# One tile in 40 is stored row by row, from two queues

### What is the reference?

```python
qkv = x @ qkv_w + qkv_b                      # q, k: 4 heads x 8; v: 4 heads x 16
qe = q[s] * scale + (edge_attr @ q_rpe_w + q_rpe_b)
ke = k[t] + (edge_attr @ k_rpe_w + k_rpe_b)
ve = v[t] + (edge_attr @ v_rpe_w + v_rpe_b)
compat = einsum('ehd,ehd->eh', qe, ke)
attn = softmax of compat over the edges of each node s
out = segment_sum(ve * attn, s)
x = layernorm(x + out)
```

### What does the change do?

The body becomes 40 units with a single in units 0, 10, 20 and 30 (of four tiles each: one tile in 40), and the first two singles, those of units 0 and 10, are left out. That makes 78 singles where there were 50. Each single's rows are split: 80 are stored from ScalarE's queue (eight in each of ten units) and 48 from SyncE's (12 in each of four pairs). There are four `held` buffers in place of two. `FETCH` moves from 7 pairs after the single to 8, ScalarE's first rows from 9 units after it to 10, and SyncE's rows begin 10 pairs after it. The unrolled units ahead of the loop go from 32 to 80.

```diff
-BODY = 32
-APART = BODY // 2
-SINGLE = (0, APART)
-N_SINGLE = 2 * (NCH // BODY)
-BY_ACT, BY_SP = 128, 0
+BODY = 40
+SINGLE = (0, 10, 20, 30)
+FIRST_SINGLE = 2
+SINGLE_UNITS = [BODY * b + first for b in range(NCH // BODY) for i, first in enumerate(SINGLE) if len(SINGLE) * b + i >= FIRST_SINGLE]
+BY_ACT, BY_SP = 80, 48
 ACT_ROWS = 8
-SP_ROWS = 16
-STAGE, FETCH, SP_FROM = 6, 7, 8
-ACT_FROM = 9
+SP_ROWS = 12
+STAGE, FETCH, SP_FROM = 6, 8, 10
+ACT_FROM = 10
+WINDOWS = 4
 ROW_BYTES = ROW * 4
-assert NCH % BODY == NU and APART % NU == 0 and BY_ACT + BY_SP == P
-assert BY_ACT // ACT_ROWS <= APART and BY_SP // SP_ROWS <= APART // PU
+assert NCH % BODY == NU and BODY % NU == 0 and BY_ACT + BY_SP == P and BY_ACT % ACT_ROWS == 0 and BY_SP % SP_ROWS == 0
...
-        held = [sb(f"held{i}", [P, ROW]) for i in range(2)]
+        held = [sb(f"held{i}", [P, ROW]) for i in range(len(SINGLE))]
...
-        UNROLLED = max(BODY, 4 * NU)
+        UNROLLED = 2 * BODY
...
-        def single_in(k, it, size, back):
-
-            for i, first in enumerate((0, size // 2)):
-                if (first + back) % size == k:
-                    body = it - (first + back) // size
-                    n = 2 * body + i
-                    if isinstance(n, int) and not 0 <= n < N_SINGLE:
+        def single_in(k, it, per_step, back):
+
+
+            size = BODY // per_step
+            for i, first in enumerate(SINGLE):
+                at = first // per_step + back
+                if at % size == k:
+                    body = it - at // size
+                    if isinstance(body, int) and BODY * body + first not in SINGLE_UNITS:
                         return None
...
-            def stage(i, n, body):
+            def stage(i, n, unit, earlier):
                 sp.wait_ge(offset_made, n + 1)
                 sp.sem_inc(sp_passed, 1)
-                sp.wait_ge(totalled, APART * n + 1)
+                sp.wait_ge(totalled, unit + 1)
                 sp.sem_inc(sp_passed, 1)
-                if not (isinstance(body, int) and body < 1):
-                    rows_landed(sp, i, body)
-                sp.dma_start(held[i][:, :], recs[0][:, CT - 1, 0:ROW]).then_inc(staged, 16)
+                if not (isinstance(earlier, int) and earlier < 1):
+                    sp.wait_ge(act_rows_out[i], 16 * BY_ACT * earlier)
+                    sp.sem_inc(sp_passed, 1)
+                    sp.wait_ge(sp_rows_out[i], 16 * BY_SP * earlier)
+                sp.dma_start(held[i][:, :], recs[SINGLE[i] % NU][:, CT - 1, 0:ROW]).then_inc(staged, 16)
                 sp.dma_start(offset_dram[i].rearrange("(p a) -> p a", a=1), offset[i][:, :]).then_inc(staged, 16)
 
             def fetch(i, n):
                 sp.wait_ge(staged, 32 * n + 32)
                 sp.dma_start(offset_row[i][:, :], row_of(offset_dram[i])).then_inc(rowed, 16)
 
-            def rows_out(i, n, k):
-                if k == 0:
+            def rows_out(i, n, part):
...
             def singles(k, it):
-                for k_out in range(BY_SP // SP_ROWS):
-                    found = single_in(k, it, APART, SP_FROM + k_out)
+                for part in range(BY_SP // SP_ROWS):
+                    found = single_in(k, it, PU, SP_FROM + part)
                     if found:
-                        rows_out(found[0], found[1], k_out)
-                found = single_in(k, it, APART, STAGE)
+                        rows_out(*found[0:2], part)
+                found = single_in(k, it, PU, STAGE)
                 if found:
                     stage(*found)
-                found = single_in(k, it, APART, FETCH)
+                found = single_in(k, it, PU, FETCH)
                 if found:
                     fetch(*found[0:2])
...
-                    found = single_in(k, it, BODY, ACT_FROM + part)
+                    found = single_in(k, it, 1, ACT_FROM + part)
```

More of the change, by code:

```diff
@@ L559, in sort_stage @@
         qk = [sb(f"qk{i}", [P, CT, DH]) for i in range(NS)]
-        held = [sb(f"held{i}", [P, ROW]) for i in range(2)]
+        held = [sb(f"held{i}", [P, ROW]) for i in range(len(SINGLE))]
         thirteen = sb("thirteen", [P, 1], I32)
-        offset = [sb(f"offset{i}", [P, 1], I32) for i in range(2)]
-        offset_row = [sb(f"offset_row{i}", [1, P], I32) for i in range(2)]
-        offset_dram = nc.dram_tensor("offset_dram", (2, P), I32, kind="Internal").ap()
+        offset = [sb(f"offset{i}", [P, 1], I32) for i in range(len(SINGLE))]
+        offset_row = [sb(f"offset_row{i}", [1, P], I32) for i in range(len(SINGLE))]
+        offset_dram = nc.dram_tensor("offset_dram", (len(SINGLE), P), I32, kind="Internal").ap()
         rec_bytes = rec_dram.rearrange("r f -> (r f)").unsqueeze(0).bitcast(U8)
@@ L597, in sort_stage @@
             sem(n) for n in ("scaled_13", "offset_made", "staged", "rowed", "act_passed", "sp_passed"))
-        act_rows_out = [[sem(f"act_rows_out{i}{k}") for k in range(2)] for i in range(2)]
-        sp_rows_out = [[sem(f"sp_rows_out{i}{k}") for k in range(2)] for i in range(2)]
+        act_rows_out = [sem(f"act_rows_out{i}") for i in range(len(SINGLE))]
+        sp_rows_out = [sem(f"sp_rows_out{i}") for i in range(len(SINGLE))]
         LOADS = {False: 16 * 3, True: 16 * 2}
@@ L603, in sort_stage @@
         PART = NB // PARTS
-        sent = [sum(u * CT + m < REAL_TILES for u in range(c, NCH, NU) for m in range(CT)) - (N_SINGLE if c == 0 else 0) for c in range(NU)]
+        sent = [sum(u * CT + m < REAL_TILES for u in range(c, NCH, NU) for m in range(CT)) - sum(u % NU == c for u in SINGLE_UNITS) for c in range(NU)]
         UNITS = {False: 0, True: NCH}
@@ L627, in pair_steps @@
             with eng.Fori(UNROLLED // BODY, NCH // BODY) as it:
-                for k in range(APART):
-                    step(APART * it + k, k % NPS, TURNS * it + k // NPS, k, it)
+                for k in range(BODY // PU):
+                    step(BODY // PU * it + k, k % NPS, TURNS * it + k // NPS, k, it)
             for q in range(NP - NPS, NP):
@@ L634, in in_body @@
             return (at % size, at // size) if it is None else (k, it)
-        def single_in(k, it, size, back):
-            for i, first in enumerate((0, size // 2)):
-                if (first + back) % size == k:
-                    body = it - (first + back) // size
-                    n = 2 * body + i
-                    if isinstance(n, int) and not 0 <= n < N_SINGLE:
+        def single_in(k, it, per_step, back):
[5 more added lines that the diff above has]
+                    if isinstance(body, int) and BODY * body + first not in SINGLE_UNITS:
                         return None
-                    return i, n, body
+                    return i, len(SINGLE) * body + (i - FIRST_SINGLE), BODY * body + first, body - (i < FIRST_SINGLE)
             return None
[L647 to L650, removed]
         def all_rows_landed(eng):
-            for i in range(2):
-                rows_landed(eng, i, N_SINGLE // 2)
+            for i, first in enumerate(SINGLE):
+                singles = sum(u % BODY == first for u in SINGLE_UNITS)
+                eng.wait_ge(act_rows_out[i], 16 * BY_ACT * singles)
+                eng.wait_ge(sp_rows_out[i], 16 * BY_SP * singles)
         def row_out(eng, at, row, i, landed):
@@ L658, in row_out @@
             eng.dma_start(rec_bytes[0:1, bass.ds(at, ROW_BYTES)],
-                          held[i][row:row + 1, :].bitcast(U8)).then_inc(landed[row % 2], 16)
+                          held[i][row:row + 1, :].bitcast(U8)).then_inc(landed, 16)
         def pair_of(j, turn):
@@ L691, in load_loop @@
                 sp.dma_start(dst_i[:, :], dst_tiles).then_inc(dst_in, 16)
-            windows = [sp.alloc_register(f"window{general}{k}") for k in range(APART)]
+            windows = [sp.alloc_register(f"window{general}{k}") for k in range(WINDOWS)]
             rows = [sp.alloc_register(f"sp_row{general}{k}") for k in range(SP_ROWS)]
-            def stage(i, n, body):
+            def stage(i, n, unit, earlier):
                 sp.wait_ge(offset_made, n + 1)
                 sp.sem_inc(sp_passed, 1)
-                sp.wait_ge(totalled, APART * n + 1)
+                sp.wait_ge(totalled, unit + 1)
                 sp.sem_inc(sp_passed, 1)
-                if not (isinstance(body, int) and body < 1):
-                    rows_landed(sp, i, body)
-                sp.dma_start(held[i][:, :], recs[0][:, CT - 1, 0:ROW]).then_inc(staged, 16)
+                if not (isinstance(earlier, int) and earlier < 1):
[3 more added lines that the diff above has]
+                sp.dma_start(held[i][:, :], recs[SINGLE[i] % NU][:, CT - 1, 0:ROW]).then_inc(staged, 16)
                 sp.dma_start(offset_dram[i].rearrange("(p a) -> p a", a=1), offset[i][:, :]).then_inc(staged, 16)
@@ L707, in fetch @@
                 sp.dma_start(offset_row[i][:, :], row_of(offset_dram[i])).then_inc(rowed, 16)
-            def rows_out(i, n, k):
-                if k == 0:
+            def rows_out(i, n, part):
```

(41 more changed lines are left out.)

### What did one profiled run look like?

One profiled execution on the slowest core, in us unless ns is written; L12 is line 12 of the kernel. 1 busy time (PEld: TensorE's weight loads), 2 busy tenths in 40 slices (PEclk: granted clock), 3 DMA queues, 4 the chain that ended last, 5 costly groups with the idle time before them and its releaser, 6 DMA issues. The chain is left out here.

```text
span 4741.4 us, 99348 instructions
## 1 busy us (share of the span) xinstructions
PE 3922.8 (83%) x18881; PEld 3525.4 (74%) x18881; DVE 3956.2 (83%) x17378; ACT 2852.3 (60%) x5384; POOL 3504.5 (74%) x3616
## 2 busy tenths in 40 slices
PE   7788888788888887888888888888888888679987
PEld 6787777777777777777777777777777777557765
DVE  7898888788878887888888888888888888679998
ACT  3566666566666665666666666666666666435556
POOL 1677777777777777777777777777777777768887
PEclk6555555555555555555555555555555555589999
DMA  7544444334444443434444444444343444689997
GB/s 196 145 142 138 132 133 140 128 134 134 134 134 134 134 134 127 141 127 138 130 134 134 134 134 133 134 132 134 128 139 130 133 134 135 130 350 385 365 351 257
DMA packets 345350, 765.93 MB, mean 162 GB/s; under 512 B 165682, under 2 KB 223987, under 8 KB 331695
## 3 DMA queue, kind: packets, MB, share of 16 engines
q1 hardware_dynamic: 210105, 387.89, 26.6%
q0 software_dynamic: 121920, 370.75, 22.2%
q10 hardware_dynamic: 12800, 2.69, 0.4%
HBM read 570.57 MB, written 187.77 MB: 160 GB/s over the span
## 5 line engine op out<-in xcount | busy, mean ns | idle before, releaser
L784 POOL DMA_INDIRECT rec_dram<-recs,place_i x3173 | 3043.1, 959 | 1001.7 <-issue 932.9
L971 PE MATMUL ps_feat<-w_in,edge_in 83*128 83x128 f32 x6464 | 1613.1, 431 | 262.5 <-ACT recs L994 252.0
L971 PEld LDWEIGHTS ps_feat<-w_in,edge_in 83*128 83x128 f32 x6464 | 1451.2, 329 | 305.9 <-ACT recs L994 209.1
L953 PE MATMUL ps_look<-free_rec,lo_hotT 128*128 128x98 f32 x6464 | 1610.1, 431 | 3.5 <-ACT lo_hotT L1016 2.7
L826 DVE SCALAR_TENSOR_TENSOR matches<-ids_b,digit,ps_const 128x128 bf16<-128x128 int16 (+3 forms) x3232 | 1568.2, 539 | 0.0
L953 PEld LDWEIGHTS ps_look<-free_rec,lo_hotT 128*128 128x128 f32 x6464 | 1473.9, 333 | 4.0 <-ACT lo_hotT L1016 2.9
L994 ACT ACTIVATE recs<-ps_feat 128x512 f32<-128x512 f32 x808 | 482.4, 597 | 579.9 <-DMA rec_dram<-recs,place_i 334.5
L943 PE MATMUL ps_cnt<-hi_hot,lo_hot 128*128 128x98 bf16 x3232 | 410.7, 278 | 414.6 <-ACT free_rec L1067 357.2
L943 PEld LDWEIGHTS ps_cnt<-hi_hot,lo_hot 128*128 128x128 bf16 x3232 | 240.9, 128 | 646.8 <-ACT free_rec L1067 584.1
L836 DVE CUSTOM_DVE_ANT_0 picked<-hi_hot,ps_look 128x98 f32<-128x98 bf16 x3232 | 628.6, 249 | 53.8 <-issue 50.4
L847 DVE SCALAR_TENSOR_TENSOR place_i<-first,rank 128x4 int32<-128x4 f32 x808 | 129.7, 160 | 628.9 <-ACT recs L994 617.8
(11 more groups left out here) (193 smaller groups left out, 2490.5 us busy)
## 6 DMA issues: line engine op xcount, KB each, us to landing
ids_b<-id_dram SPq DMA_DIRECT2D x404, 768.0 KB
rec_dram<-held ACTq DMA_DIRECT2D x6400, 0.4 KB
rec_dram<-recs,place_i POOLq DMA_INDIRECT x3173
edge_in<-in_attr SPq DMA_DIRECT2D x404, 72.0 KB
w_in<-kv_dram SPq DMA_DIRECT2D x404, 24.0 KB
qx_dram<-qx SPq DMA_DIRECT2D x7, 679.0 KB, 16.1
kv_dram<-kvt SPq DMA_DIRECT2D x14, 336.0 KB, 3.8
xt<-in_xT SPq DMA_DIRECT2D x14, 224.0 KB, 3.8
```

The source lines that it names most:

```text
L784: pool.indirect_dma_start(rec_dram[:, :], bass.IndirectOffsetOnAxis(place_i[j][:, m:m + 1], 0), recs[j][:, m, 0:ROW], None).then_inc(scatt ...
L953: last = nc.tensor.matmul(ps_look[j % NS][:, m, 0:NB], lo_hotT[jp % 2][:, edges_of(j, m)], free_rec[j % 2][:, :], start=True, stop=True)
L971: last = nc.tensor.matmul(ps_feat[j % 2][:, m, :], edge_in[jp][0:K_ROWS, tile], w_in[jp][0:K_ROWS, :], start=True, stop=True)
```

### What were the times without the change?

| | before |
|---|---|
| median of 3 runs | 4746.77 us (4742.97 to 4750.65) |
| profiled execution | 4743.15 us, span 4741.4 us |
| PE busy | 3922.8 us (83%) |
| DVE (VectorE) busy | 3956.2 us (83%) |
| ACT (ScalarE) busy | 2852.3 us (60%) |
| POOL (GpSimd) busy | 3504.5 us (74%) |
| granted TensorE clock, mean | 0.562 |
| scatters of rows by GpSimd | 3173, the first at 119.7 us, the last at 4152.0 us |
| row stores from ScalarE's queue | 6400 |

### What happened to the run time?

The kernel now needs 14.5% more time.

The changed kernel took 5436.24 us (median of 4 runs) against 4745.11 us for the kernel before: a ratio of 1.145 (95% interval 1.143 to 1.1475), or 691 us more. A single disturbed run of 6146 us is not in the ratio.

What follows compares the result with a forecast made beforehand. GpSimd's scatters alone would give 4711 us, but ScalarE's waits were taken to set the pace: 200 us per forty units against 197, 55 us over some 19 bodies. Added to 4711 that gave 4765 us, range 4705 to 4835.

Steps and rivals of the forecast that it cites:

- 28 scatters fewer save 35 us: GpSimd in the sort stage: 28 scatters go at 1.26 us each, 35 us off, 4711 us if GpSimd stays the limit.
- ScalarE becomes the limit through this wait, past a threshold: Sort stage: waiting for row numbers, ScalarE takes 200 us for forty units, 3 us above GpSimd's 197.
- the wait that can be hidden: ScalarE needs 175 us of GpSimd's 197 per forty units, leaving 22 us, 5.5 us for each of four singles.
- The wait itself: ScalarE, ten units after a single, waits 6.2 us for the row numbers that SyncE fetches.
- the landing of the fetch: SyncE's fetch of the row numbers: 2 to 2.5 us, an estimate, entered in the sum as 2.2 us.
- the head start of the pair: SyncE's pair with the fetch starts its loads 2.1 us before ScalarE's step, which is subtracted from the wait.
- the floor of 4711 us: Whole kernel: the time if GpSimd stays the limit, with 35 us taken off for 28 scatters.
- a unit of ScalarE's: Sort stage: ScalarE, issuing eight row stores per unit, takes 4.37 us per unit when nothing holds it.
- the loop's turn overlaps with one of the waits: ScalarE idles 5 us where its loop turns, on the same step as one of the four waits.
- SyncE stays idle for part of each pair: SyncE in the sort stage: it keeps idle time in each pair, and the added stores are small.

### Why was the prediction wrong?

The forecast was 4765 us, with a range of 4705 to 4835 us, and 0.50 for slower. The kernel took 5436 us. The side was the likelier of the two forecast, the size was far off.

**The main cause of the outcome.** ScalarE, at the head of the step ten units after each single, waits about 12.5 us for the row numbers, which SyncE fetches from DRAM. It does so at each of 78 singles; ten units take 58.6 us in place of 49.7, and 78 x 8.9 = 694 us is the 691 us measured. Asking one unit later, with nothing else changed, took 302 us off, and asking two units later 555 us. With that and the fetch moved ahead of the twelve stores of its pair, the kernel took 4722 us, less than the kernel before, which took 4749 us beside it. So the split in itself and SyncE's 3744 stores cost next to nothing once the row numbers come in time.

**That 28 scatters fewer save 35 us: right.** A scatter costs 1.26 us in both traces. The saving can't be seen in the changed kernel, where GpSimd runs out of work (its waits for VectorE's totals are 514.6 us), but it is there once the wait is gone: the last scatter then starts 38.6 us sooner than before, and the kernel is 26 us faster.

**That ScalarE becomes the limit through this wait, past a threshold: right as a mechanism.** The forecast put the wait that can be hidden at 5.5 us for each single. With all 128 rows from ScalarE's queue and one single in 16 units, at the same distances of 8 pairs and 10 units, the wait was 3.7 us at each single and the time 4744 us, the same as before; ScalarE had about 6 us to spare there. In the changed kernel and its variants, median waits of 6.0 to 12.5 us went with 4881 to 5436 us, the more the longer the wait, and one of 0.2 us with 4722 us. Where the threshold lies between 0.2 and 6.0 us no run shows; by the changed kernel's own unit of 4.53 us it would be (197 - 40 x 4.53) / 4 = 4.0 us, not 5.5.

**The wait itself: the term of the sum that failed.** It was put at 1.5 + 0.3 + 4.3 + 2.2 - 2.1 = 6.2 us: three loads, registers, twelve stores, the landing of the fetch, less the head start of the pair. One single of the changed kernel, followed through its timeline, has 1.6 + 1.4 + 4.9 + 5.8 - 1.45 = 12.2 us. Every term but the loads missed, all to the same side, and the largest miss, 3.6 of 6.0 us, is the landing. No row stood behind the 2.2 us taken for it, nor behind the 0.3 us for SyncE's reading of twelve row numbers, which took 1.2 us in the median and 1.4 us with the rest of the pause in the example. Of the 5.8 us some 0.7 are not the transfer but ScalarE's own reading of eight row numbers, which the forecast had nowhere, though the kernel before has a row for it (743 ns in the median):

```profile
L1043 ACTq TENSOR_LOAD <-offset_row x800: 324/743/1580, 162.7 to 4125.6; - x160
```

Since by the forecast the time rises only above 5.5 us, a wait twice as long made an excess ten times as large: 6.7 us in place of 0.7 for each single, and 78 x 6.7 = 523 us where 55 were forecast.

**Why the landing is long.** With no store from SyncE's queue a fetch behind the pair's loads was followed by ScalarE's going on after 3.5 us. With twelve stores in each of four pairs out of five, it took 8.8 us at the same place in the pair, 8.6 us when it stood ahead of the loads too, and 6.1 us where it stood behind the stores. So moving the fetch up by 6.3 us gave only 3.4 us per single. The fetch is not alone in this. The records of single packets, which no view shows, show the same of ScalarE's row stores, in the other queue. With all rows from that queue, at the old distances and at the new, they began to move at most 1.4 us after their issue, in the median of each of the 16 units. After the change it was at most 1.0 us in the first eight of the ten units, but 7.9 and 6.2 us in the last two, those just before ScalarE asks. The Trainium skill, page "DMA: Bandwidth & Descriptors", section "Issuing engines are not separate DMA queues", says that DMAs started by different engines run on the same 16 DMA engines and interleave. The trace agrees: with SyncE's stores added, the stores of ScalarE's queue wait 6 to 8 us in the same stretch.

Which of the transfers held the others back isn't shown. One candidate that no run tests is the pair of copies that SyncE makes for each single, of its rows to `held` and of its row offsets to DRAM, two pairs before the fetch (18 us before it in the example). Between 500 and 4000 us, 1994 packets took over 0.8 us each after the change, 33 for each single, and 87% of them began 2 to 12 us after the second of these copies was issued; with all rows from ScalarE's queue at the same distances they were 10 for each single, 76% of them there. So the slow packets go with the copies by their time, and there are more of them with SyncE's stores; that is no proof, and how the two work together stays open.

**What was left out.** 523 us above the floor of 4711 us come to 5234 us, 202 us short of the 5436 us measured, or 2.6 us for each single. The forecast took 4.37 us for a unit of ScalarE's from five units; between 500 and 4000 us the mean of the units with no wait over 1.5 us is 4.53 us after the change (511 of them) and 4.45 us before it (626). That is 1.6 us in ten units, half of it already there before the change. The median wait is 0.3 us above the example's, and pauses of ScalarE elsewhere in its steps add some. The forecast that the loop's turn overlaps with one of the waits held: with ScalarE asking two units later the turn appeared by itself, as 5.7 us of idle time in the median, where the changed kernel shows only the four waits. The forecast that SyncE stays idle for part of each pair was too rosy: between 300 and 4000 us it waited for TensorE 190 times, and before the change 372 times.

### What carries over to other kernels?

When a change moves work into an engine that fetches something small for another, the question is not how busy that engine is but how long before its use the small thing is asked for and what stands ahead of it, both in the sequencer and among the DMAs. Take the landing time of such a transfer from a trace of a queue that is as full as the new one will be; an empty one's is no bound. The reading of numbers into registers is a term of its own, on both engines. And where a ring of buffers hides waits up to a threshold, put the threshold beside the wait's uncertainty before choosing a range: past it each further microsecond counts in full, times the number of turns.

### What did the runs show of the hardware that was not expected?

A transfer of 512 bytes from DRAM into one partition took 3.5 us until the waiting engine went on, in a queue with loads only, and 8.8 us at the same place with 48 single-row stores per ten units added to that queue; some 0.7 us of either is the engine's own reading of eight numbers into registers (741 ns in the median). The reading of twelve took SyncE 1187 ns in the median. In the changed kernel's last two of ten units, row stores of ScalarE's queue began to move 7.9 and 6.2 us after their issue, against at most 1.0 us in the first eight. The turn of ScalarE's loop cost 4.7 us of idle time in the median with a body of 32 units, and with a body of 40 units 5.7 us (4.2 to 8.1) where ScalarE asked two units later, 4.8 us where the fetch was moved up as well. So the longer body shows no clear price.
